# A routed transformer block in one kernel: third chunk's scatters alternating with returns, zeros stored late from ScalarE's queue, last pieces' second share scaled by ScalarE

### Which function is being tuned?

```python
x = x + attn_a(layernorm(x))        # 16 heads of 8, with a position bias
x = x + ffn(layernorm(x))
x = x + attn_b(layernorm(x))        # 16 heads of 8, no position bias
x = x + ffn(layernorm(x))
def ffn(x):                          # 8 experts, 512 hidden
    probs = softmax(x @ gate_w.T)
    topk_probs, topk_idx = top_k(probs, 2)
    all_out = relu(x @ w1[e] + b1[e]) @ w2[e] + b2[e]   # for each expert e
    return sum(all_out[topk_idx] * topk_probs)
```

### What does the change do?

The third chunk's scatters begin after 24 returns instead of 39, one to each return instead of two. The fetches of the first two pieces move from steps 74 and 76 to 88 and 90, and their addition from step 80 to 96. The zeros get a buffer of their own and are stored by ScalarE after batch step 13 of each attention, not by SyncE after step -1. Of the last two pieces ScalarE multiplies the second share by its gate, and VectorE adds it for eight tiles in one operation. The normalisation of the last rows moves ahead of the steps, with its square root under the routing; the second chunk's `find_experts` goes from there to step 16. The table of places is copied later, out of memory that it shares with the logits.

```diff
 class Norm:
+    def begin(self, dve, part):      # var = mv_all + eps
     def on_vector(self, dve, part=0):
+        self.begin(dve, part)
+        self.finish(dve, part)       # reciprocal and correction, as before
 # attention_phase, SyncE after step -1
-                    if s == -1:
-                        router.clear_sorted(sp, zeros)
 # attention_phase, ScalarE after a step
+                    if s == BATCH - 3:
+                        router.clear_sorted(act)
 # attention_phase, VectorE, ahead of heads0 of step 0
-                                dve.wait_ge(router.zeros_stored, 16 * ZERO_STORES)
 # Tables
+        self.zeros = sb("zeros", [P, ZERO_ROWS * ROW_WORDS])
 # ffn_phase
-        NORM_STEP, KEEP_STEP = 1, 17
+        KEEP_STEP, SECOND_STEP = 17, 16
-        FETCH_STEPS = {74: 0, 76: 1}
-        COMBINE_STEP = 80
+        FETCH_STEPS = {88: 0, 90: 1}
+        COMBINE_STEP = 96
+        BACK_FIRST = 24
+        LAST_PIECES = CHUNK_START[2] // PIECE
 # ffn_phase, GpSimd
-                for n in range(SLOT_START[1]):
+                for n in range(BACK_FIRST):
                     give_back(n)
-                done = SLOT_START[1]
-                for n in range(0, 2 * CHUNK_TILES[2], 2):
-                    scatter(2, n, n + 2)
+                done = BACK_FIRST
+                for n in range(2 * CHUNK_TILES[2]):
+                    scatter(2, n, n + 1)
                     give_back(done)
                     done += 1
 # ffn_phase, ScalarE
                 router.exponentials(act, 1)
+                router.norm.on_scalar(act, 1)
-                    if s == NORM_STEP:
-                        router.norm.on_scalar(act, 1)
...
                 tile_steps(step)
+                for j in range(LAST_PIECES, PIECES):
+                    act.wait_ge(pieces_loaded[j % 4], 16 * 2 * (j // 4 + 1))
+                    for t in range(PIECE):
+                        share, n = returned_rows[:, j % 4, t, EMBD:2 * EMBD], j * PIECE + t
+                        last = nc.scalar.activation(share, share, ACT.Copy, scale=gates[:, 1, n:n + 1])
+                    last.then_inc(second_scaled, 1)
 # ffn_phase, VectorE
-                    for i in range(2):
+                    scaled = j >= LAST_PIECES
+                    for i in range(1 if scaled else 2):
...
+                    if scaled:
+                        dve.wait_ge(second_scaled, j - LAST_PIECES + 1)
+                        x_rows = x_sb[:, j * PIECE:(j + 1) * PIECE, :]
+                        last = nc.vector.tensor_tensor(x_rows, x_rows, returned_rows[:, j % 4, :, EMBD:2 * EMBD], ALU.add)
...
-                    if s == NORM_STEP:
-                        router.norm.on_vector(dve, 1)
-                        router.mark_rows(dve, NORM_EARLY * TILES, ALL_TILES)
+                    if s == SECOND_STEP:
+                        find_experts(1)
...
+                router.norm.begin(dve, 1)
                 for part in range(4):
                     router.route(dve, 1, part)
+                router.norm.finish(dve, 1)
+                router.mark_rows(dve, NORM_EARLY * TILES, ALL_TILES)
...
                 find_experts(0)
-                find_experts(1)
```

More of the change, by code:

```diff
@@ L194, in on_scalar, with finish @@
         self.nc.scalar.activation(self.root[:, span], self.var[:, span], ACT.Sqrt).then_inc(self.root_ready, 1)
+    def begin(self, dve, part):
+        span = slice(*self.parts[part])
+        self.nc.vector.tensor_scalar(self.var[:, span], self.mv_all[:, span, 1], LN_EPS, None,
+                                     ALU.add).then_inc(self.var_ready, 1)
     def on_vector(self, dve, part=0):
+        self.begin(dve, part)
+        self.finish(dve, part)
+    def finish(self, dve, part):
         span = slice(*self.parts[part])
         nc, var, root, rstd = self.nc, self.var[:, span], self.root[:, span], self.rstd[:, span]
-        nc.vector.tensor_scalar(var, self.mv_all[:, span, 1], LN_EPS, None, ALU.add).then_inc(self.var_ready, 1)
         dve.wait_ge(self.root_ready, part + 1)
@@ L315, in attention_phase @@
         heads_outT = sb("heads_outT", [P, SEQ])
-        zeros = heads_out[:].rearrange("p t e -> p (t e)")[:, 0:ZERO_ROWS * ROW_WORDS]
         stats = sb("stats", [P, TILES, 6])
@@ L842, in after @@
                         router.begin_scatter(pool, 10 if biased else 20)
-                nc.gpsimd.memset(zeros, 0.0).then_inc(router.zeros_set, 1)
-                pool.wait_ge(router.zeros_set, 1)
                 if load:
@@ L938, in step @@
                         for at, what, stage in VECTOR_SIDE:
-                            if what == "heads0" and at == slot and final(st, 0):
-                                dve.wait_ge(router.zeros_stored, 16 * ZERO_STORES)
                             if at == slot and on(stage):
@@ L970, in after @@
                         tables.on_vector(dve, b_ps[:, 1, :])
+                    if load and s == 0:
+                        tables.keep_places(dve)
                     if s != -2:
@@ L1173, in __init__ @@
         self.tile_starts = sb("tile_starts", [P, EXPERTS, max(CHUNK_TILES)])
-        self.places_int = ctx.enter_context(nc.sbuf_tensor("tb_places_int", [P, SLOT_START[-1] + 2 * ALL_TILES], I32))
+        self.zeros = sb("zeros", [P, ZERO_ROWS * ROW_WORDS])
+        self.places_int = None
         self.places = sb("places", [P, SLOT_START[-1] + 2 * ALL_TILES])
@@ L1200, in on_gpsimd @@
         pool.wait_ge(self.marked, 3)
+        nc.gpsimd.memset(self.zeros[:], 0.0).then_inc(self.marked, 1)
+        pool.wait_ge(self.marked, 4)
         nc.gpsimd.iota(self.places_int[:, 0:SLOT_START[-1]], [[P, SLOT_START[-1]]], base=0,
                        channel_multiplier=1).then_inc(self.marked, 1)
-        pool.wait_ge(self.marked, 4)
+        pool.wait_ge(self.marked, 5)
         nc.gpsimd.iota(self.places_int[:, SLOT_START[-1]:], [[P, ALL_TILES], [ALL_TILES * P, 2]],
@@ L1218, in on_vector @@
         dve.wait_ge(self.marked_v, 1)
-        dve.wait_ge(self.marked, 5)
-        nc.vector.tensor_copy(self.places[:], self.places_int[:]).then_inc(self.marked_v, 1)
-        dve.wait_ge(self.marked_v, 2)
         dve.wait_ge(self.gate_full, 1)
@@ L1224, in on_vector, with keep_places @@
         dve.wait_ge(self.gate_kept, 1)
+    def keep_places(self, dve):
+        dve.wait_ge(self.marked, 6)
+        self.nc.vector.tensor_copy(self.places[:], self.places_int).then_inc(self.marked_v, 1)
+        dve.wait_ge(self.marked_v, 2)
 class RouteSpace:
@@ L1266, in __init__ @@
         self.returned_rows = spaces.rows[:, 0:ALL_TILES * EMBD].rearrange("p (n t e) -> p n t e", t=PIECE, e=2 * EMBD)
-        self.zeros_set = sem("zeros_set")
         self.zeros_stored = sem("zeros_stored")
@@ L1313, in temp, with clear_sorted @@
         return self.temps[:, i * size:(i + 1) * size].rearrange("p (t e) -> p t e", e=EXPERTS)
-    def clear_sorted(self, sp, zeros):
-        sp.wait_ge(self.zeros_set, 1)
-        zeros = zeros.rearrange("p (o e) -> p o e", o=1)
+    def clear_sorted(self, eng):
+        eng.wait_ge(self.tables.marked, 4)
+        zeros = self.tables.zeros[:].rearrange("p (o e) -> p o e", o=1)
         for dram in self.xs_dram:
@@ L1323, in clear_sorted @@
             runs = rows[:, 0:whole].rearrange("p (n e) -> p n e", e=size)
-            sp.dma_start(runs, zeros.broadcast_to(list(runs.shape))).then_inc(self.zeros_stored, 16)
+            eng.dma_start(runs, zeros.broadcast_to(list(runs.shape))).then_inc(self.zeros_stored, 16)
             if whole < rows.shape[1]:
-                sp.dma_start(rows[:, whole:], zeros[:, 0, 0:rows.shape[1] - whole]).then_inc(self.zeros_stored, 16)
+                eng.dma_start(rows[:, whole:], zeros[:, 0, 0:rows.shape[1] - whole]).then_inc(self.zeros_stored, 16)
     def mark_rows(self, dve, lo, hi):
@@ L1550, in ffn_phase @@
         ys_ready = sem("ys_ready")
+        second_scaled = sem("second_scaled")
         combined = sem("combined")
@@ L1892, in hybrid @@
         tables.ident = ident
+        tables.places_int = route_space.logits[:].rearrange("p t e -> p (t e)").bitcast(I32)[
+            :, 0:SLOT_START[-1] + 2 * ALL_TILES]
         norm_space = [ctx.enter_context(nc.sbuf_tensor(n, [P, ALL_TILES], F32)) for n in ("rt_var", "rt_root")]
```

### What did one profiled run look like?

How to read it: one execution, slowest core, us unless ns; L and a number is a source line. 1 busy time by engine, 2 the same in 40 slices (tenths; PEclk the granted TensorE clock), 3 DMA queues, 4 the chain that set the end, 5 groups by cost and what they waited for, 6 DMA issues and landing times. The chain is left out here.

```text
span 2761.2 us, 50215 instructions
## 1 busy us (share of the span) xinstructions
PE 2254.3 (82%) x14901; PEld 1098.9 (40%) x14901; DVE 1976.7 (72%) x3613; ACT 1722.5 (62%) x3924; POOL 1446.0 (52%) x1578
## 2 busy tenths in 40 slices
PE   2689899989989848859915799999999989589595
PEld 0122222222222328858911122222222224489495
DVE  7668777877878755637676688888888885666367
ACT  2377777777777615535602687887878875266363
POOL 3467777777776567777722121221221203677774
PEclk9699999999999969989955899999999999699898
DMA  5844335434444032232336644354354432333326
GB/s 147 225 121 110 93 85 130 102 85 118 109 95 99 19 112 75 79 95 80 86 82 193 158 113 121 90 132 110 86 138 98 105 84 68 86 79 81 97 76 188
DMA packets 326653, 293.54 MB, mean 106 GB/s; under 512 B 43872, under 2 KB 309432, under 8 KB 326488
## 3 DMA queue, kind: packets, MB, share of 16 engines
q1 hardware_dynamic: 302712, 250.91, 36.9%
q0 software_dynamic: 17728, 36.47, 3.9%
q10 hardware_dynamic: 6064, 4.33, 0.5%
HBM read 153.50 MB, written 136.18 MB: 105 GB/s over the span
## 5 line engine op out<-in xcount | busy, mean ns | idle before, releaser
L929 DVE TENSOR_REDUCE aa_row_max<-aa_a_ps 128x2 f32<-128x1024 f32 x512 | 601.7, 1220 | 192.6 <-PE aa_a_ps L592 186.9
L929 DVE TENSOR_REDUCE ab_row_max<-ab_a_ps 128x2 f32<-128x1024 f32 x512 | 601.8, 1219 | 167.9 <-PE ab_a_ps L592 162.4
L719 ACT ACTIVATE wide_space<-aa_b_ps 128x512 f32<-128x512 f32 x1024 | 575.3, 599 | 229.1 <-PE aa_b_ps L610 223.5
L719 ACT ACTIVATE wide_space<-ab_b_ps 128x512 f32<-128x512 f32 x1024 | 575.3, 599 | 177.3 <-PE ab_b_ps L610 171.1
L1733 ACT ACTIVATE f_hiddenT<-f_up_ps,wide_space 128x128 f32<-128x128 f32 x1192 | 341.0, 369 | 258.1 <-PE f_down_ps L1701 246.3
L818 POOL TENSOR_TENSOR wide_space<-wide_space,aa_band 128x576 f32<-128x576 f32 x256 | 360.3, 1407 | 205.7 <-ACT wide_space L719 205.7
L610 PE MATMUL aa_b_ps<-aa_q_stack,aa_k_stack 99*128 99x512 bf16 x1024 | 370.0, 396 | 67.8 <-ACT wide_space L719 31.1
L610 PE MATMUL ab_b_ps<-ab_q_stack,ab_k_stack 99*128 99x512 bf16 x1024 | 367.1, 392 | 61.6 <-ACT wide_space L719 30.6
L1651 POOL DMA_INDIRECT results_dram<-f_ys,f_return_to x298 | 347.6, 1167 | 108.5 <-DVE f_ys L1780 58.9
L1691 PE MATMUL f_up_ps<-f_xsT,wide_space 128*128 128x128 f32 x2384 | 330.7, 283 | 39.0 <-DVE wide_space L1769 36.5
L1468 POOL DMA_INDIRECT sorted_dram<-rows_space,rt_slot_of x256 | 267.1, 1043 | 123.8 <-issue 76.6
(11 more groups left out here) (267 smaller groups left out, 2698.3 us busy)
## 6 DMA issues: line engine op xcount, KB each, us to landing
f_xs<-sorted_dram SPq DMA_DIRECT2D x298, 65.0 KB, 1.9
aa_q_parts_dram<-rows_space SPq DMA_DIRECT2D x48, 384.0 KB, 7.1
aa_k_stack<-aa_k_parts_dram SPq DMA_DIRECT2D x96, 192.0 KB
aa_q_stack<-aa_q_parts_dram SPq DMA_DIRECT2D x96, 192.0 KB
ab_q_parts_dram<-rows_space SPq DMA_DIRECT2D x48, 384.0 KB, 7.1
ab_k_stack<-ab_k_parts_dram SPq DMA_DIRECT2D x96, 192.0 KB
ab_q_stack<-ab_q_parts_dram SPq DMA_DIRECT2D x96, 192.0 KB
rows_space<-results_dram SPq DMA_DIRECT2D x32, 512.0 KB, 6.4
```

The costliest lines, as they stand in the source:

```text
L719: nc.scalar.activation(probs[:, slot % (2 * GROUP), c, :], b_ps[:, c % 2, :], ACT.Exp).then_inc(exp_done, 1)
L929: nc.vector.reduce_max(by_head[:, GROUP * g + 2 * i:GROUP * g + 2 * i + 2, c], a_ps[:, 2 * i:2 * i + 2, :], AX.X).then_inc(max_taken, 1)
```

### What were the times without the change?

| | |
|---|---|
| median of three runs | 2762.23 us |
| the profiled execution's own time | 2763.09 us |
| its span in the profile | 2761.2 us |
| TensorE busy | 2254.3 us (82%) |
| VectorE busy | 1976.7 us (72%) |
| ScalarE busy | 1722.5 us (62%) |
| GpSimd busy | 1446.0 us (52%) |
| granted clock of TensorE, mean | 0.921 |

### Did it help?

The kernel now needs 0.71% less time.

The kernel after takes 2741.59 us (median of four runs, 2737.55 to 2747.53), the kernel before beside it 2761.47 us (2759.63 to 2764.44). The ratio is 0.9929, with a 95% interval of 0.9908 to 0.9949: 19.9 us faster, where 42 us were forecast. The profiled execution of after is its slowest run.

The account below looks back on a forecast made before the run. SyncE's queue was taken to bound the expert phase. From 2762 us, 48 came off for two expert phases and 4 for the last combine, 10 were added for the zeros: 2720 us, range 2698 to 2744.

Parts of the forecast that it names:

- The stop in the expert phase: SyncE's fetch at step 74 awaits the third chunk's last scatter; 14 more steps, 26 us, fit ahead of the wait.
- late returns starve the ring of results: Expert phase: late returns starve the ring of 52 results and eat the 14 steps; part of the 2780 us case, slower 0.06.
- The alternation: Third chunk's scatters between returns: almost nothing gained, last scatter at operation 87 instead of 86 after the second chunk's.
- The size of the expert phases: Later fetches save 22 us per expert phase, up to 4 more by the clock; two phases give 48 us.
- the clock: TensorE at the expert-phase stop: up to 4 us more per phase where the short stop leaves its clock up.
- the last combine: Loses 16 of its 96 operations of 0.27 us, gains two wide ones: 2 us each, 4 in all.
- a later release: Expert phase: last scatter a little late, at 2580 to 2584 us; 4 us taken off the 26 for it.
- the step that failed: Zeros issued by ScalarE inside the attention loop instead of SyncE: net 5 us lost per attention, 10 in all.
- The hold of about 17 us: Zeros' issue held SyncE's queue some 17 us, 14.6 in one store; ScalarE between exponentials now stands that long.
- a saving at the start: Start of each attention: the zeros store's cost goes away, a TensorE wait of 9.7 us among it.
- the bytes crowd out the stack loads: Attention: ScalarE held some 35 us, its queue sharing engines with stack loads; part of the 2780 us case, slower 0.06.

### Why was the prediction right about the cause of the gain and wrong about its size?

The change made the kernel 19.9 us faster (2761.47 to 2741.59 us; ratio 0.9929, 0.9908 to 0.9949). The forecast was 2720 us, a gain of 42, with a range of 2698 to 2744 us.

**Main cause.** Moving SyncE's fetches of the first two returned pieces from steps 74 and 76 to 88 and 90, with their addition behind them, is worth about 39 us: the kernel before with that alone took 2719.61 us against 2758.77. The zeros, moved from SyncE's queue at the start of an attention to ScalarE's queue near its end, cost 25 of them, because their issue holds ScalarE and with it its exponentials for 20.5 to 22.0 us in each attention: the kernel after with the zeros put back took 2716.52 us against 2741.59. All other parts of the change together are worth some 3 us (2719.61 against 2716.52), less than the spread of the runs of either of these two kernels.

**The stop in the expert phase: right.** It was read that the fetch waits for the third chunk's last scatter, and that tile loads stand behind it on the same queue. With the fetch 14 steps later the queue was silent for 14.8 instead of 31.2 us and TensorE's wait there fell from 29.4 to 13.1 us in the second expert phase, and from 28.2 to 13.6 in the first. The rival, that late returns starve the ring of results, did not come: VectorE, which fills the ring, shows no wait for returns.

**The alternation: right.** It was said to bring almost nothing, by a count of operations ahead of the last scatter (86 and 87). With the scatters put back in the old order the kernel took 2740.05 us, and the queue was released at 231.2 instead of 231.1 us from the start of the second expert phase (233.9 instead of 236.2 in the first).

**The size of the expert phases: too large.** The forecast took 22 us for each, 2 more for the clock, and 2 for the last combine, 52 in all; 40.0 were measured (22.3 and 17.7). Three terms were off, and no run separates their shares:

- 4 us were taken off for a later release, and it came 5.3 and 6.2 us later. With only the fetches moved it came 1.8 and 3.6 us later. Part of that is pace: GpSimd's operations from the first to the last scatter of the third chunk came 1.41 us apart after (62 steps in 87.6 us) and 1.37 before (46 in 63.1), since before, the last 20 us of that stretch fell in the stop, where they come 1.26 us apart.
- The clock was not kept up. In the second expert phase it still falls to 0.50 (1.2 GHz), from about 2589 to 2602 us, and TensorE works again from 2596.3: some 6 us of work at the low clock behind the stop. Before, TensorE began again at 2588.1 and the clock was back at 1.00 (2.4 GHz) by 2592.
- The last combine did take 1.9 us less (2713.63 to 2737.74 after, 26.03 us before), but the execution ends 8.0 us behind it instead of 4.7. The eight stores of the output now go out in 12.5 instead of 15.6 us, so the last finds the transfer engines still busy with those ahead of it: it lands 5.2 instead of 3.2 us after its issue. That was read from the trace and not tried.

**The zeros: the step that failed.** The sentence was "I put the net at 5 us lost per attention, 10 in all". The hold of about 17 us was taken over from SyncE and set against a saving at the start, 12 us by the difference, that was guessed.

Measured were 13.0 and 11.5 us lost in the profiled executions, and 12.5 per attention by the run with the zeros put back. From the last bias addition of GpSimd to the end of the attention, after takes 175.1 and 172.1 us, before 153.8 and 151.3: 21.3 and 20.8 us lost, which is the gap in the exponentials (22.0 and 20.5 us) to within 1 us. At the start, from the second to the third bias addition, 14.4 and 9.0 us are saved, 11.7 on average. The guessed saving thus came out on average, which is luck, and the term that was too small is the hold, 21 us and not 17: the four issues took 17.5 and 17.8 us on SyncE before, and 22.4 and 21.0 on ScalarE after. Against the kernel after with the zeros put back, which differs in nothing else, the end of the attention is 26.3 and 21.5 us longer (it takes 148.8 and 150.6 us there). In the first attention another 5 us lie in the batch loop (432.5 us after, 427.4 before, from the eighth bias addition on); it took 429.7 to 432.9 us in the profiled executions of the four experiments, whatever they changed, and this spread stays unexplained.

The rival was that the bytes crowd out the stack loads. It falls: with the same zeros stored from the same queue in nine pieces, each issue took at most 0.42 us and the kernel 2699.35 us, 42.2 less than after. And in the kernel after itself the exponentials went on as soon as the issue had returned, while the stores were still landing and the transfer engines moved 284 GB/s. What costs is the issue. The store that held ScalarE for 16.3 us is small: 133 kB (128 partitions of 2 rows of 520 bytes) right behind two stores of together 7.2 MB (108 rows a partition). The same 133 kB took at most 0.42 us to issue among the pieces, so what was issued just ahead of the store holds it, and not the store itself. What ends the hold stays open: it ended some 10 us before the larger of the two stores ahead had landed, and a fourth store, of 2.6 MB, was then issued in 0.99 us.

The Trainium skill, "DMA: Bandwidth & Descriptors", "Issuing engines are not separate DMA queues", says that starting transfers on several engines saves only the sequencer's time to initiate them, which it calls usually small beside the transfer. The trace agrees for the pieces (0.34 to 0.42 us of issue, 2.7 to 10.3 us to landing) and not for the four stores in a row, whose issue kept ScalarE from its exponentials for 20.5 to 22.0 us, while they took 15.1 to 29.9 us to land.

### What carries over to other kernels?

A wait on a queue stops everything queued behind it, so put an instruction that may wait as late as its result allows; what is saved ahead of it, while its release stays where it was, only makes the wait longer. Price a large store by the time its issue holds the engine, not only by its bytes. Issue it from an engine whose work can wait (2716.52 us here), or in pieces with time between them (2699.35 us, against 2741.59 for the four stores in a row). When four engines pass work through two buffers, 20 us of one are 20 us of all.

### What did the runs show of the hardware that was not expected?

The issue of a small store can hold the issuing engine for many us when several MB were issued on its queue just ahead: 16.29 and 17.10 us on ScalarE for a store of 133 kB behind 7.2 MB, 13.96 and 14.58 us for the same store on SyncE. How much has to stand ahead was not measured; in pieces of at most 1.4 MB (128 partitions of 7 runs of 1,560 bytes), one every 6 us, no issue took more than 0.42 us.

GpSimd's indirect transfers were issued 1.26 us apart while TensorE stood still for a tile, and 1.41 us apart on average over the whole stretch of the third chunk's scatters in the kernel after, most of which lies ahead of the stop. Why they are slower there was not tried.
